# Where the gate is applied: tanh back into PSUM, products on VectorE

## The diff under test

The tanh is written over its input in bank 3, `gth` goes, and with it the addition of 1 on ScalarE and the products on GpSimd. VectorE multiplies all eight tiles, reading the tanh from PSUM. Bank 3 is therefore free for the next projection once the product is done (`s_y`), where it was free after the tanh (`s_th`). The product of tile 0 stands in step 1, those of tiles 1 to 7 in steps 2, 4, ..., 14, always at i = 1 of the four parts of VectorE's step. ScalarE still rounds the high halves of tiles 0 to 3. The second projection of the gate comes after the products of step 1 as one piece.

```diff
 CHAIN_IN_B = (4, 5, 4, 2, 0)
-GATE_POOL = 4
+Y_ACT = 4
 STEP_R2 = 0
...
         h3 = sb("h3", [P, TOK], F16)
-        gth = sb("gth", [P, TOK], F32)
         gy = sb("gy", [P, 2, TOK], F32)
...
         s_v = sem("v_ready")
-        s_th1 = sem("gate_tanh_plus_one")
-        s_y = sem("y_ready_dve")
-        s_yp = sem("y_ready_pool")
+        s_y = sem("y_ready")
         s_yhi = sem("y_hi_dve")
...
 
-            if e < GATE_POOL:
-                return s_pool, nth(c, GATE_POOL, e + 1)
-            return s_dve, nth(c, KE - GATE_POOL, e - GATE_POOL + 1)
+            if e < Y_ACT:
+                return s_pool, nth(c, Y_ACT, e + 1)
+            return s_dve, nth(c, KE - Y_ACT, e - Y_ACT + 1)
 
...
                 act.wait_ge(s_z_ps, nth(c, 8, e + 1))
-                if e == 0:
-                    if ran(c - 1):
-                        act.wait_ge(*gated(s_yp, s_y, c - 1, KE - 1))
-                else:
-                    act.wait_ge(*gated(s_yp, s_y, c, e - 1))
-                nc.scalar.activation(gth[:, :], work[ZBANK][:, :], ACT.Tanh,
+                nc.scalar.activation(work[ZBANK][:, :], work[ZBANK][:, :], ACT.Tanh,
                                      bias=bz_half[:, e:e + 1], scale=0.5 / W_SCALE).then_inc(s_th, 1)
 
-            def gate_plus_one(c, e):
-                act.wait_ge(s_th, nth(c, 8, e + 1))
-                nc.scalar.activation(gth[:, :], gth[:, :], ACT.Copy, bias=1.0).then_inc(s_th1, 1)
-
             def y_hi(c, e):
-                act.wait_ge(s_yp, nth(c, GATE_POOL, e + 1))
+                act.wait_ge(s_y, nth(c, KE, e + 1))
                 if e >= 3 or ran(c - 1):
...
                         gate_tanh(R.m, 1)
-                    if R.has_m and (s == 1 or (s % 2 == 0 and 2 < s < 2 * GATE_POOL)):
-                        gate_plus_one(R.m, s // 2)
                     a, z = chain_in_a(s) if R.has_f and not R.first else (0, 0)
...
                             ln_apply(R.d, 2, t, x1b, x1b, s_on)
-                    if R.has_m and s % 2 == 1 and 1 < s < 2 * GATE_POOL:
+                    if R.has_m and s % 2 == 1 and 1 < s < 2 * Y_ACT:
                         y_hi(R.m, s // 2)
...
                         x1_apply(R.b, s - STEP_X1B)
-                    if R.has_m and s == 2:
-                        gate_plus_one(R.m, 1)
                     if s >= KF:
...
                 dve.wait_ge(s_th, nth(c, 8, e + 1))
-                nc.vector.scalar_tensor_tensor(gy[:, e % 2, :], gth[:, :], 1.0, gy[:, e % 2, :], ALU.add, ALU.mult)\
+                nc.vector.scalar_tensor_tensor(gy[:, e % 2, :], work[ZBANK][:, :], 1.0, gy[:, e % 2, :], ALU.add, ALU.mult)\
                     .then_inc(s_y, 1)
...
             def y_hi(c, e):
-                dve.wait_ge(*gated(s_yp, s_y, c, e))
+                dve.wait_ge(s_y, nth(c, KE, e + 1))
                 if e >= 3 or ran(c - 1):
...
                             keep_tail(R.f, 0)
-                        if R.has_m and s % 2 == 0 and GATE_POOL <= s // 2 < KE:
-                            if i == (2 if s < 2 * KE - 2 else 3):
-                                gate(R.m, s // 2)
-                            if i == 3:
-                                y_hi(R.m, s // 2)
+                        if R.has_m and i == 1 and (s == 1 or (s % 2 == 0 and 0 < s < 2 * KE)):
+                            gate(R.m, s // 2)
+                        if R.has_m and i == 3 and s % 2 == 0 and Y_ACT <= s // 2 < KE:
+                            y_hi(R.m, s // 2)
                     if R.has_m and (s == 0 or (s % 2 == 1 and s < 2 * KE - 1)):
...
                 nc.gpsimd.tensor_tensor(zT[:, m, :], zT[:, m, :], tmp[:, m - 2, :], ALU.add).then_inc(s_zp, 1)
-
-            def gate(c, e):
-
-                pool.wait_ge(s_v, nth(c, 8, e + 1))
-                pool.wait_ge(s_th1, nth(c, GATE_POOL, e + 1))
-                nc.gpsimd.tensor_tensor(gy[:, e % 2, :], gth[:, :], gy[:, e % 2, :], ALU.mult).then_inc(s_yp, 1)
 
...
                         silu_lo(R.b, s - 1)
-                    if R.has_m and s % 2 == 0 and 2 * GATE_POOL <= s < 2 * KE:
+                    if R.has_m and s % 2 == 0 and 2 * Y_ACT <= s < 2 * KE:
                         y_lo(R.m, s // 2)
...
                                 fc2_add(R.b, s - LAG, m)
-                    if R.has_m and (s == 1 or (s % 2 == 0 and 0 < s < 2 * GATE_POOL)):
-                        gate(R.m, s // 2)
-                    if R.has_m and (s == 2 or (s % 2 == 1 and 1 < s < 2 * GATE_POOL)):
+                    if R.has_m and (s == 2 or (s % 2 == 1 and 1 < s < 2 * Y_ACT)):
                         y_lo(R.m, (s - 1) // 2)
...
                     if ran(R.b):
-                        pe.wait_ge(s_th, nth(R.b, 8, 8))
+                        pe.wait_ge(s_y, nth(R.b, 8, 8))
                 for k in range(KD):
...
                 if banks[item] == ZBANK:
-                    return s_th, nth(R.b, 8, 8)
+                    return s_y, nth(R.b, 8, 8)
                 if banks[item] == 0:
...
                     if e >= 1:
-                        pe.wait_ge(s_th, nth(R.m, 8, e))
+                        pe.wait_ge(s_y, nth(R.m, 8, e))
                     elif R.has_f:
...
                         if ran(R.b):
-                            pe.wait_ge(s_th, nth(R.b, 8, 8))
+                            pe.wait_ge(s_y, nth(R.b, 8, 8))
                 mm = in_proj(work[ZBANK][:, :], R.slot_m, KE + e, k)
...
                             products(R, 1, i)
-                            if R.has_m and i > 0:
-                                z_proj(R, 1, i - 1)
                         if R.has_m and 1 < e < KE:
...
                     if R.has_m and e == 1:
-                        z_proj(R, 1, KD - 1)
+                        for k in range(KD):
+                            z_proj(R, 1, k)
                     if R.has_m and e < KE:
```

## What the kernel has to compute

```python
x_proj, z = split(x @ W_in + b_in)            # 1024 features each
x_conv = causal_depthwise_conv4(x_proj)
h[t] = tanh(x_conv[t] @ A + h[t-1])           # 16 states, 1024 steps in turn
y = sigmoid(z) * (h @ C.T + Dp * x_conv)      # the gate
x = layernorm(x + y @ W_out + b_out)
n = layernorm(x) * gamma + beta
f = silu(n @ w1 + b1)                         # w1, w2: integers, scaled by groups of 128 rows
x = layernorm(x + (x + 0.5*(f @ w2 + b2)))
```

## Baseline

| | |
|---|---|
| time, median of 3 runs | 2245.12 us (2242.89 to 2245.33) |
| profiled execution | 2242.57 us, span 2240.8 us, mean granted TensorE clock 0.983 |
| TensorE (PE) busy | 2104.5 us (94%) |
| VectorE (DVE) busy | 1787.0 us (80%) |
| ScalarE (ACT) busy | 1616.3 us (72%) |
| GpSimd (POOL) busy | 1233.1 us (55%) |
| chain that ended last, by engine | PE 74%, issue 9%, DVE 8%, ACT 6%, POOL 1%, DMA 1% |

### Profiler output for the unedited kernel

The page is one execution under the profiler, slowest core; times in us unless marked ns, Lnnn a source line. Parts: engine busy times, 40 slices in busy tenths (PEclk is TensorE's granted clock), DMA queues, the critical chain, the costliest instruction groups (busy, mean ns, idle before and its releaser), DMA issues.

```text
span 2240.8 us, 32115 instructions
## 1 busy us (share of the span) xinstructions
PE 2104.5 (94%) x10112; PEld 940.7 (42%) x10112; DVE 1787.0 (80%) x2784; ACT 1616.3 (72%) x3217; POOL 1233.1 (55%) x975
## 2 busy tenths in 40 slices
PE   5789999999999999999999999999999999997976
PEld 2234444444444444444444444444444444443432
DVE  6567787887878888797888878788787888876777
ACT  2556777778777777877778777777877777777666
POOL 0244637466473756646476563746647375664746
PEclk8899999999999999999999999999999999998989
DMA  5320001001010000101000000100101000000000
GB/s 160 107 91 1 29 11 35 23 20 38 1 48 11 29 29 19 38 1 48 10 29 29 19 29 10 36 22 20 38 1 48 10 29 29 20 20 1 38 12 26
DMA packets 14824, 68.14 MB, mean 30 GB/s; under 512 B 1936, under 2 KB 2576, under 8 KB 9408
## 3 DMA queue, kind: packets, MB, share of 16 engines
q1 hardware_dynamic: 14656, 66.10, 8.4%
HBM read 49.32 MB, written 16.78 MB: 29 GB/s over the span
## 4 chain that ended last, share of the span: by engine, by line
PE 74%; issue 9%; DVE 8%; ACT 6%; POOL 1%; DMA 1%; DVEq 0%; ACTq 0%; POOLq 0%; SPq 0%
PE work L1097 9%; PE work L1000 8%; PE work L1001 8%; PE work L1002 8%; PE work L1098 8%; PE work L1085 8%; PE work L1086 7%; PE acc L1002 4%; PE acc L1000 4%; PE acc L1001 4%; DVE ffn_tmp L777 3%; PE work L1119 1%; DVE zT L797 1%; PE work L1131 1%; PE acc L1033 1%
## 5 line engine op out<-in xcount | busy, mean ns | idle before, releaser
L777 DVE SCALAR_TENSOR_TENSOR ffn_tmp<-work,par,ffn_tmp 128x512 f32<-128x512 f32 x768 | 572.2, 745 | 148.2 <-PE work L1086 121.3
L938 POOL TENSOR_TENSOR zT<-zT,tmp 128x512 f32<-128x512 f32 x416 | 542.3, 1315 | 172.3 <-ACT tmp L513 167.9
L931 POOL TENSOR_TENSOR f_ring<-ffn_tmp,f_ring 128x512 f16<-128x512 f32 x256 | 317.5, 1240 | 470.0 <-ACT f_ring L498 470.0
L797 DVE SCALAR_TENSOR_TENSOR zT<-work,par,zT 128x512 f32<-128x512 f32 x544 | 404.5, 744 | 183.3 <-PE work L1098 183.1
L513 ACT ACTIVATE tmp<-work,par 128x512 f32<-128x512 f32 x416 | 284.0, 683 | 252.8 <-PE work L1098 251.6
L1000 PE MATMUL work<-xT_ring,win 128*128 128x512 f16 x1024 | 391.9, 383 | 39.6 <-DVE xT_ring L691 19.3
L1097 PE MATMUL work<-f_ring,q 128*128 128x512 f16 x1024 | 390.1, 381 | 30.3 <-DVE ffn_tmp L777 15.6
L1085 PE MATMUL work<-nT,q 128*128 128x512 f16 x1024 | 390.7, 382 | 15.3 <-ACT zT L506 8.3
L1001 PE MATMUL work<-xT_ring,win 128*128 128x512 f16 x1024 | 391.4, 382 | 0.0
L1002 PE MATMUL work<-xT_ring,win 128*128 128x512 f16 x1024 | 390.9, 382 | 0.0
L1086 PE MATMUL work<-nT,q 128*128 128x512 f16 x1024 | 390.0, 381 | 0.0
(11 more groups left out here) (87 smaller groups left out, 2847.7 us busy)
## 6 DMA issues: line engine op xcount, KB each, us to landing
conv_acc<-xT_dram SPq DMA_DIRECT2D x32, 512.0 KB, 3.7
xr<-x_dram SPq DMA_DIRECT2D x16, 1024.0 KB, 4.9
out_dram<-x1b SPq DMA_DIRECT2D x15, 1024.0 KB, 3.8
x1b<-q_dram SPq DMA_DIRECT2D x4, 1024.0 KB, 4.7
ffn_tmp<-q_dram SPq DMA_DIRECT2D x4, 1024.0 KB, 4.8
x1b<-win_dram SPq DMA_DIRECT2D x2, 1024.0 KB, 8.3
ffn_tmp<-win_dram SPq DMA_DIRECT2D x2, 1024.0 KB, 7.2
x1b<-wout_dram SPq DMA_DIRECT2D x1, 1024.0 KB, 4.9
```

Of the source, the lines that this page charges most:

```text
L777: nc.vector.scalar_tensor_tensor(fa[:, s % 2, :], bank(c, "fc1", (s, g))[:, :], col(COL_S1 + KD * s + g), fa[:, s % 2, :], ALU.mult, ALU.a ...
L797: nc.vector.scalar_tensor_tensor(zT[:, m, :], src[:, :], scale, zT[:, m, :], ALU.mult, ALU.add).then_inc(s_zd, 1)
L931: nc.gpsimd.tensor_tensor(f_ring[:, s % 3, 1, :], fs[:, s % 2, :], f_ring[:, s % 3, 0, :], ALU.subtract).then_inc(s_flo, 1)
L938: nc.gpsimd.tensor_tensor(zT[:, m, :], zT[:, m, :], tmp[:, m - 2, :], ALU.add).then_inc(s_zp, 1)
```

## Measured

The edit cost 2.3% of the run time.

The changed kernel takes 2295.81 us in the median of 4 runs (2292.02 to 2298.26), against 2244.01 us for the kernel before (4 runs). The ratio is 1.0227, with a 95% interval of 1.0212 to 1.0242, so it is 51.8 us slower. The profiled execution has a span of 2292.9 us at a mean granted clock of 0.985, where it was 0.983; the clock has no part in it.

What follows compares the result with a forecast made beforehand. The prediction took TensorE, busy 94% of the span, to set the pace. Costs of 37 us less a credit of 18 us gave 19 us above 2245, so 2264 us, range 2234 to 2288.

Steps and rivals of the forecast that it cites:

- the term for the products of steps 2, 4 and 6: VectorE's gate products in steps 2, 4 and 6 of a round: a third taken as not absorbed, costing 10 us.
- The credit of 18 us for ScalarE's shorter queue: ScalarE loses its additions and its waiting for GpSimd's product: a third of 59 us, rounded down to 18 us, saved.
- Step 1: The gate's second projection waits for the product on VectorE, not only the tanh: 1 us of TensorE per round, 16 us.
- Step 8: The gate moves ahead of the last convolution step, which the u product waits for: 0.68 us per round, 11 us.

## Review

### Why the prediction missed, though it had the direction

The main cause of the 51.8 us: GpSimd's four gate products per round were put into VectorE's queue in steps 1 to 6, and TensorE waits there for what stands in that queue. The products of tiles 1 to 3, in steps 2, 4 and 6, cost 33.5 us, as they delay the reads that TensorE waits for; cutting them to one element, which leaves out the rest of these tiles' gate, gave that back. The product of tile 0, in step 1, cost 23.4 us, because TensorE's next projection into the same PSUM bank waits for it; moving it to the end of step 0, right behind the sum that it multiplies, gave that back. With both undone the kernel took 2240.03 us, 55.8 us less than the changed kernel.

- The forecast was slower, and said that VectorE's products, not GpSimd's lost work, would decide. That held. The time of 2264 us, and the range up to 2288, did not hold: the sum was 19 us where 51.8 were measured.
- **The step that failed most is the term for the products of steps 2, 4 and 6**, of which two thirds were taken as absorbed by VectorE's idle time, so that 10 us were left. They cost 33.5 us. Two things were wrong. First, they added far more work than their own length: a middle round of the changed kernel keeps VectorE busy for 3.25 us more in steps 1 to 7 than one with these products cut, of which the products are 1.6 us. Most of the rest is the convolution steps that they push into GpSimd's additions, as in step 4 from 0.74 to 1.45 us: 28 such steps in the changed kernel, none with the products cut, 19.7 us longer together. Second, only a third of this was absorbed: VectorE's idle time in these steps is 3.08 us per round, and 4.08 us with the products cut. The round is the remaining 2.27 us longer (38.38 against 36.11 us). The prediction called VectorE nearly without idle time in this stretch (the kernel before has 3.93 us in 37.57 there), which does not go with two thirds absorbed.
- **The credit of 18 us for ScalarE's shorter queue** was put down to the wrong engine. It was set as a third of 59 us (which is 19.7). With the additions left out of the kernel before, 40 of these 59 us, the time fell by 2.5 us, and ScalarE's reads then waited longer for TensorE. There is a relief in the change, from elsewhere: with the three products cut, steps 1 to 7 took 36.11 us (10.99 + 12.51 + 12.61), against 37.57 in the kernel before. Leaving the additions out gave 0.14 us of these 1.46 (37.43 us). As 1.46 us are 23 us in 16 rounds, the size of the credit was near by luck. The convolution steps of VectorE took 395.8 us in the kernel before and 363.6 us with both losses undone, as these groups add up (columns: busy us, mean ns | idle before). The kernel before:

```profile
L712 DVE SCALAR_TENSOR_TENSOR conv_acc<-xp,par,conv_acc 128x512 f32<-128x512 f32 x256 | 205.2, 845 | 0.0
...
L716 DVE SCALAR_TENSOR_TENSOR xp<-xp,par,conv_acc 128x512 f32<-128x512 f32 x128 | 109.7, 881 | 0.0
...
L707 DVE TENSOR_SCALAR conv_acc<-xp,par 128x512 f32<-128x512 f32 x128 | 80.9, 660 | 9.5 <-ACT xp L443 9.5
```

  The changed kernel with both losses undone:

```profile
L696 DVE SCALAR_TENSOR_TENSOR conv_acc<-xp,par,conv_acc 128x512 f32<-128x512 f32 x256 | 190.1, 786 | 0.0
L700 DVE SCALAR_TENSOR_TENSOR xp<-xp,par,conv_acc 128x512 f32<-128x512 f32 x128 | 107.9, 866 | 0.0
...
L691 DVE TENSOR_SCALAR conv_acc<-xp,par 128x512 f32<-128x512 f32 x128 | 65.6, 540 | 11.0 <-ACT xp L440 10.8 <-issue 0.2
```

  The timelines show GpSimd's missing gate products as the source: in the kernel before, two convolution steps per round in 14 rounds started beside such a product and were 26.6 us longer together than undisturbed ones of their kind. No run took GpSimd's products away by themselves.
- **Step 1** was read rightly, as a wait of TensorE for a product that stands third in VectorE's queue, but estimated at 1 us per round, 16 us. It was 1.51 us per round, 23.4 us by the run that moved the product. The order of the projection, which was not in the sum, added 4.2 us when it was made alone.
- **Step 8**, where the gate moves ahead of the last convolution step of the round, was given 0.68 us per round, because TensorE's product behind that step (the u product) waits for it. Between steps 7 and 9 a round lost 0.53 us. The timeline of VectorE has the first read of step 8 and that convolution step. In the kernel before, where the convolution step started at 1163.15 and took 0.74 us:

```profile
1159.18 0.75 DVE L797 SCALAR_TENSOR_TENSOR zT<-work,par,zT 128x512 f32<-128x512 f32 x1 [0.65 <-PE work L1098]
```

  In the changed kernel:

```profile
1186.19 0.75 DVE L781 SCALAR_TENSOR_TENSOR zT<-work,par,zT 128x512 f32<-128x512 f32 x1 [0.71 <-PE work L1073]
...
1190.66 0.74 DVE L700 SCALAR_TENSOR_TENSOR xp<-xp,par,conv_acc 128x512 f32<-128x512 f32 x1
```

  From the read to the end of the convolution step it is 4.71 us before and 5.21 after. This fits the forecast, but no run undid the move alone.
- Not foreseen: 0.72 us per round between step 13 and the next step 0, where the input's low halves are computed. VectorE's 64 instructions for them, which read and write SBUF alone, took 68.6 us in place of 60.7. Of the 52 that the timeline of either kernel lists singly, the 39 beside an instruction of GpSimd took 1.11 us in the mean before and 1.31 after, the 13 beside none 0.67 to 0.68 us in both, so they met GpSimd's work at a worse moment. That this makes up the 0.72 us was not isolated.

### What to carry to other kernels

Whether a second engine has room is read from the stretch, by adding up its work there step by step against the first engine's, not from its share of the span. Idle time in the stretch counts only in part: here it took up a third of what was added. What is added also moves the work behind it, and that can bring it to lie beside another engine's work that lengthens it. When a result is written back into the bank that it came from, the bank's next user waits for one more reader; put that reader right behind its inputs in its engine's queue before anything else. A credit for an unburdened engine needs a row in which somebody waited for it.

### What the runs showed of the hardware

The same product on VectorE took 673 to 693 ns with the tanh in PSUM, though 94 of the 128 ran beside an instruction of GpSimd, and 674 to 1681 ns, with a median of 923, with the tanh in SBUF and the products in the same places of the program. A convolution step that reads and writes SBUF alone took 1.45 us in the kernel before, beside a product of GpSimd. The timeline of VectorE there (start us, length us):

```profile
1139.78 1.45 DVE L707 TENSOR_SCALAR conv_acc<-xp,par 128x512 f32<-128x512 f32 x1
```

The timeline of GpSimd there:

```profile
1139.68 1.27 POOL L944 TENSOR_TENSOR gy<-gth,gy 128x512 f32<-128x512 f32 x1
```

The same step in the changed kernel with the products of tiles 1 to 3 cut to one element, where GpSimd's next instruction started at 1148.82 us, took 0.54 us. VectorE's timeline there:

```profile
1148.01 0.54 DVE L691 TENSOR_SCALAR conv_acc<-xp,par 128x512 f32<-128x512 f32 x1
```

So VectorE's instructions on SBUF alone were lengthened beside GpSimd's work, and the products with the tanh in PSUM were not. Which of the two started first decided it. Among VectorE's convolution steps and low halves of the input that the timeline of the changed kernel lists singly, all 114 that started while an instruction of GpSimd was under way took longer than the rest of their kind, 0.92 us or more; the 42 during which GpSimd started only later took 0.54 or 0.74 us, as did those of their kind beside none (0.54 to 0.75 us). The Trainium skill, "GPSIMD Engine Reference", section "Specifications", says that GpSimd's ways to SBUF are shared with VectorE and that the two get in each other's way when VectorE's instruction has two SBUF inputs or runs in a performance mode that uses two ports; the trace agrees for the product with its two SBUF inputs, with 923 ns in the median against 680 ns. ScalarE's tanh took 653 ns in the mean with its result in PSUM, and 679 ns with it in SBUF. Writing the tanh back into PSUM has this much to its credit: of the two kernels in which VectorE does all eight products in the changed places, the one with the tanh in PSUM took 2295.81 us and the one with it in SBUF 2313.07 us.
